# A graph network on one core: attention rows and message means stored by row block, and the output projection issued ahead of the scores

## What was changed

`e_attn` and `m_mean` are written by VectorE grouped by row block: slot 4p + j goes to column 128j + p, so neighbouring elements of the write lie 512 bytes apart. The inputs are read in the order in which they lie. `project_out` and `project_update` then take 128 neighbouring columns as the stationary operand. In TensorE's loop over the layers' steps, `project_out(v - 11)` moves from behind `project_value` to ahead of `score_heads`.

```diff
+        by_slot = lambda t: t.rearrange("f (p j) -> f p j", j=R)
+        by_block = lambda t: t.rearrange("f (j p) -> f p j", j=R)
         by_row = lambda t, j: t.rearrange("f (p j) -> f j p", j=R)[:, j, :]
...
-                            mm = pe.matmul(o, by_row(m_mean[n % 2][:, :], j), w_upc[:, 1, :], start=False,
+                            mm = pe.matmul(o, m_mean[n % 2][:, j * P:(j + 1) * P], w_upc[:, 1, :], start=False,
...
-                        mm = pe.matmul(blocks(X)[:, j, :], by_row(e_attn[:, :], j), wo[:, l, :], start=True,
+                        mm = pe.matmul(blocks(X)[:, j, :], e_attn[:, j * P:(j + 1) * P], wo[:, l, :], start=True,
                                        stop=True)
...
                 project_query(v - 2)
+                project_out(v - 11)
                 score_heads(v - 3)
                 project_value(v - 4)
-                project_out(v - 11)
                 expand(v - 4)
...
-                    dve.tensor_tensor(m_mean[q][:, :], m_sum[q][:, :], m_share[q][:, :], ALU.mult
-                                      ).then_inc(m["mean"], 1)
+                    dve.tensor_tensor(by_block(m_mean[q][:, :]), by_slot(m_sum[q][:, :]), by_slot(m_share[q][:, :]),
+                                      ALU.mult).then_inc(m["mean"], 1)
...
-                    dve.tensor_tensor(e_attn[:, :], e_sum[k % 2][:, :], e_rinv[:, :], ALU.mult).then_inc(a["attn"], 1)
+                    dve.tensor_tensor(by_block(e_attn[:, :]), by_slot(e_sum[k % 2][:, :]), by_slot(e_rinv[:, :]),
+                                      ALU.mult).then_inc(a["attn"], 1)
```

## The computation

```python
# block 0: messages
msg = relu(concat([x[src], edge_attr]) @ W_msg + b_msg)
mean_msg = segment_sum(msg, dst, n) / maximum(counts, 1)[:, None]
h = concat([x, mean_msg]) @ W_upd + b_upd          # then a layernorm, + x, relu
...
# block 1: h = x @ Wemb, and then for each of 3 layers
Q, K, V = h @ Wq[l] + bq[l], h @ Wk[l] + bk[l], h @ Wv[l] + bv[l]    # (n, 8, 16)
score = exp(clip(einsum('ehd,ehd->eh', K[src], Q[dst]) / scale, -5, 5))
wV = segment_sum(V[src] * score[:, :, None], dst)
z = segment_sum(score, dst)
attn = (wV / (z[:, :, None] + 1e-06)).reshape(n, D)
h = layernorm(h + attn @ Wo[l] + bo[l])
h = layernorm(h + relu(h @ W1[l] + b1[l]) @ W2[l] + b2[l])
```

## Baseline

| what | value |
| --- | --- |
| time, median of 3 runs | 3341.28 us |
| the profiled execution: time, span | 3336.97 us, 3335.2 us |
| TensorE matmul, weight load: busy | 2906.6 us (87%), 2152.1 us (65%) |
| VectorE, ScalarE, GpSimd: busy | 2814.1 us (84%), 2554.9 us (77%), 2298.5 us (69%) |
| L1050, `e_attn` stationary: 600 weight loads, 600 matmuls, medians | 329 ns, 397 ns |
| L904, `m_mean` stationary: 200 weight loads, 200 matmuls, medians | 320 ns, 396 ns |
| L1775, VectorE writes `e_attn`: 75, median | 679 ns |
| L1679, VectorE writes `m_mean`: 25, median | 674 ns |
| L1095, `n_relu` stationary: 2952 weight loads, 2952 matmuls, means | 191 ns, 275 ns |

### Its profile

How to read it: one execution, slowest core, us unless ns; L and a number is a source line. 1 busy time by engine, 2 the same in 40 slices (tenths; PEclk the granted TensorE clock), 3 DMA queues, 4 the chain that set the end, 5 groups by cost and what they waited for, 6 DMA issues and landing times.

```text
span 3335.2 us, 62762 instructions
## 1 busy us (share of the span) xinstructions
PE 2906.6 (87%) x16863; PEld 2152.1 (65%) x16863; DVE 2814.1 (84%) x7962; ACT 2554.9 (77%) x5795; POOL 2298.5 (69%) x1958
## 2 busy tenths in 40 slices
PE   7967787888878999999999999999999999999920
PEld 2326676767766677777777777777776767666710
DVE  8879999999996888888877888888889999999920
ACT  1548898898898888888888888888887887777710
POOL 2665676667205888888758888888568888777576
PEclk9989999999999999999999999999999999999965
DMA  2034565455434333333334333333355445445432
GB/s 88 2 77 152 164 191 176 152 172 158 141 124 135 105 112 110 116 107 119 99 112 129 107 106 114 108 118 107 105 156 150 147 146 155 144 144 150 127 104 78
DMA packets 270700, 417.52 MB, mean 125 GB/s; under 512 B 87484, under 2 KB 92493, under 8 KB 269606
## 3 DMA queue, kind: packets, MB, share of 16 engines
q1 hardware_dynamic: 231974, 349.26, 33.2%
q0 software_dynamic: 38400, 64.48, 7.5%
HBM read 244.16 MB, written 170.76 MB: 124 GB/s over the span
## 4 chain that ended last, share of the span: by engine, by line
PE 39%; DVE 30%; issue 15%; ACT 6%; DMA 4%; POOL 3%; SPq 2%; DVEq 1%; POOLq 0%; ACTq 0%
PE ps L1077 12%; DVE x_bn L335 6%; PE ps L1096 5%; PE ps L1095 5%; PE ps L1050 4%; DVE n_bn L335 4%; DVE n_norm L1833 4%; DVE x_sum L1559 3%; PE ps L1094 3%; DVE x_out L1575 2%; PE ps L1033 2%; POOL sorted_tab L672 2%; DVE x_sum L1569 2%; PE ps L1064 2%; SPq L604 2%
## 5 line engine op out<-in xcount | busy, mean ns | idle before, releaser
L762 POOL TENSOR_TENSOR n_scaled<-n_norm,g_rows 128x512 f32<-128x512 f32 x369 | 481.2, 1304 | 402.0 <-DVE n_norm L1833 398.4
L1077 PE MATMUL ps<-n_T,w 128*128 128x512 f32 x1476 | 704.0, 599 | 13.0 <-ACT n_relu L1319 12.6
L767 POOL TENSOR_TENSOR n_out<-n_scaled,c_rows 128x512 f32<-128x512 f32 x369 | 542.0, 1469 | 102.3 <-POOL n_scaled L762 102.3
L1296 ACT ACTIVATE n_norm<-n_in,n_sh,n_rs 128x128 f32<-128x128 f32 x1476 | 603.9, 482 | 0.0
L1095 PE MATMUL ps<-w,n_relu 128*128 128x128 f32 x2952 | 570.7, 275 | 0.0
L1096 PE MATMUL ps<-w,n_relu 128*128 128x128 f32 x2952 | 570.7, 275 | 0.0
L1319 ACT ACTIVATE n_relu<-ps,folded 128x512 f32<-128x512 f32 x738 | 462.3, 678 | 88.1 <-PE ps L1077 87.4
L1833 DVE TENSOR_SCALAR n_norm<-ps,n_bn,n_rs 128x128 f32<-128x128 f32 x1476 | 504.3, 404 | 13.5
L1095 PEld LDWEIGHTS ps<-w,n_relu 128*128 128x128 f32 x2952 | 445.8, 191 | 106.0 <-issue 106.0
L1077 PEld LDWEIGHTS ps<-n_T,w 128*128 128x128 f32 x1476 | 263.2, 191 | 325.9 <-issue 325.3
L1096 PEld LDWEIGHTS ps<-w,n_relu 128*128 128x128 f32 x2952 | 448.2, 192 | 0.0
(11 more groups left out here) (217 smaller groups left out, 6298.5 us busy)
## 6 DMA issues: line engine op xcount, KB each, us to landing
n_in<-h_tab SPq DMA_DIRECT2D x294, 256.0 KB, 2.7
h_tab<-n_out SPq DMA_DIRECT2D x246, 256.0 KB, 3.2
x_tab<-x_out SPq DMA_DIRECT2D x123, 256.0 KB, 4.1
h_tab<-h_out SPq DMA_DIRECT2D x123, 256.0 KB, 3.3
n_add<-x_tab SPq DMA_DIRECT2D x123, 256.0 KB, 3.1
x_in<-in_x SPq DMA_DIRECT2D x97, 256.0 KB, 4.0
out<-n_out SPq DMA_DIRECT2D x97, 256.0 KB, 2.6
e_rinv<-inv_tab SPq DMA_DIRECT2D x600, 32.0 KB
```

The source lines that it names most:

```text
L762: pool.tensor_tensor(out=n_scaled[q][:, :, :], in0=n_norm2[q][:, :, :], in1=wide(g2_rows[:, l, :]), op=ALU.mult).then_inc(f["scaled"], 1)
L767: ins = pool.tensor_tensor(out=n_out[q][:, :, :], in0=n_scaled[q][:, :, :], in1=wide(c_rows[:, l, :]), op=ALU.add)
L1077: mm = pe.matmul(bank(1 + k), w1[:, l, k * P:(k + 1) * P], n_T[r % 4][:, :], start=True, stop=True)
L1296: ins = act.activation(n_norm[r % 4][:, j, :], n_in[r % 8][:, j, :], ACT.Identity, bias=n_sh[q][:, j:j + 1], scale=n_rs[q][:, j:j + 1])
```

## Forecast, written ahead of the run

TensorE was taken to bound the three layer passes, VectorE the update stage. Projection 64 us plus filled wait 27 us gave at most 91 us; three quarters, 68 us, were counted: 3341 - 68 = 3273 us, range 3248 to 3308.

## On the chip

The kernel now needs 1.4% less time.

The changed kernel takes 3294.49 us (median of 4 runs, 3292.44 to 3299.5) against 3341.57 us for the one before (3340.19 to 3343.04): 47.1 us less, ratio 0.9862, 95% interval 0.985 to 0.9874. The forecast was 3273 us, so the direction and the range held, while the gain was 21 us smaller than forecast.

A forecast was written before the change was run, and what follows sets the result against it.

The forecast's parts named there:

- The wait for e_kq: Layers: the projection, moved ahead of the scores, fills TensorE's 26.7 us of waits for e_kq; up to 27 us less.
- Faster weight loads: Output projection on TensorE in the layers: eight unstrided passes save 0.86 us per chunk, 75 x 0.86 = 64 us.
- The ceiling of 91 us: Upper bound of the gain: 64 us from the shorter projection plus 27 us from the filled wait.
- The write on VectorE: VectorE writes e_attn with a stride of 512 bytes; it was expected to stay near its 0.68 us.
- a write at half rate: Rival: e_attn and m_mean take 0.68 us more each; about 3358 us or more; chance of slower 0.03.
- the quarter taken off the ceiling: Three quarters of 91 us counted, 68 us, for VectorE's 7% slack in the last layer and waits on other engines.
- The update stage: First stage, bound by VectorE (724 of 750 us): TensorE's saving of 21 us is off the path and gives nothing.
- VectorE in the last layer: Last layer: VectorE has only 7% of slack, one reason for counting three quarters of the upper bound.

## Afterwards

### Why the prediction was right in direction and range, and its gain too large

**The main cause of the measured 47 us (3341.57 to 3294.49, ratio 0.9862)** is TensorE's path through the projection of the attention rows, in two parts of about equal size. The new place of the projection alone, with the old layout, gave 3311.08 us; the new layout alone, in the old order, gave 3315.98 us. In the layers they save 25.6 and 29.5 us, 55.1 together, against 52.2 for the whole change there; the update stage gives 9 us back. (These come from one profiled execution of each kernel; the one before was 4.6 us shorter than its median, so that 52.2 less 9.4 makes 43 and not 47.)

**The wait for e_kq: right, size right.** The prediction put up to 27 us on the scores' wait for VectorE's e_kq, which the projection would fill, and said that the later scores cost nothing. Moving the projection alone cut that wait from 26.7 to 0.6 us and the layers by 25.6 us (by the medians the kernel took 31.9 us less).

**Faster weight loads: right, size right on TensorE.** The prediction read 0.86 us per chunk from passes at 0.217 us against 0.11. The eight loads and matmuls fell to 192 and 275 ns each, just as those of the unstrided contraction (191 and 275), one such group of eight spans 1.06 us in place of 1.90, and with VectorE's write also left plain the layers gained 66.5 us in all. The ceiling of 91 us was never reached, as the next two points say.

**The write on VectorE: wrong, and the step that failed.** The prediction expected `e_attn` to stay near 0.68 us and kept a write at half rate only as the road to a slower kernel. It took 1.07 us in the median and never less than 1.046, and `m_mean` 1.05. Leaving out only the regrouping of both writes, so that the projections take the rows in another order, brought 3274.37 us, 20 us less, 14 of them in the layers. That this lies within 2 us of the forecast is in part luck, since the quarter taken off the ceiling was a guess. The kernel still didn't become slower: TensorE's saving of 0.86 us per chunk is larger than the 0.39 us added, and even with the projection left in its old place the new layout took 3315.98 us.

**The update stage: forecast as nothing, in truth a loss.** That TensorE's 21 us there are off the path was right: VectorE is busy 726 of 750 us, and with the faster projections but plain writes the last `m_mean` started at 929.5 us, against 929.0 before. For the same reason the dearer write is on the path. With it the last `m_mean` started at 935.7 us, 6.7 later than before, three quarters of the 24 x 0.38 = 9 us added up to there, and the layers began 9.4 us later. The other 2.7 us lie behind the last `m_mean` and aren't isolated.

**VectorE in the last layer: right in kind, and roughly counted.** The prediction had TensorE end the path in all three layers, and took a quarter of the ceiling off for VectorE's small slack in the last one and for other waits. In the last layer VectorE adds x1 to every tile, and the distance of two chunks fell only by 0.31 us, against 0.85 in the first two layers; the new layout alone left it where it was (25.11 to 25.13 us). Before the change the chain of waits passes the projection there for each of some 22 chunks, after it never: the addition on VectorE stands in its place, 57 us of the chain in 560 against 32. With the addition left out of both kernels the distance fell by 0.67 us, and the whole change was worth 55.3 us (3323.88 to 3268.63) in place of 47.1. So the addition takes about 8 us of the gain (in the layers the traces say 62.4 us against 52.2), and the dearer write about 14. With the 52.2 us measured in the layers that makes some 74 of the 91, if the two add up, which no run tested. The remaining 17 us aren't isolated. More than half of them lie in the last layer: with the writes left plain the distance fell by 1.08 us in the first two layers, of a ceiling of 0.86 + 27 / 75 = 1.22, and by 0.44 in the last. What the traces show besides is that TensorE after the change waits 18.7 us ahead of turning the edge rows, for an addition of VectorE, and that the chain runs less over TensorE (27% in place of 39%) and more over ScalarE (14% in place of 6%).

### What to carry to other kernels

A stride that is taken away from the engine on the path is paid where it goes: price the strided write on the other engine (here 0.39 us per 128x512 float32 for the output, and 0.43 for both inputs in its place) and ask in each stage separately which engine sets the end, because the same layout, with the old order, gained 0.54 us per chunk in the first two layers, where TensorE did, gained nothing in the last, where VectorE and its queue took part, and cost 0.3 in the update stage, where VectorE did. Work that is ready early is worth moving into a wait even if nothing gets shorter: it gave as much here as the faster loads. Where the chain before alternates between two engines, a ceiling read from one of them can be too high, since the other one can take over before it is reached: here 52 of 91 us came.

### What the runs showed of the hardware

A strided tensor_tensor of 128x512 float32 on VectorE costs 1.6 times a plain one (1070 and 1104 ns against 679), whether one output is written at a step of 512 bytes or two inputs are read at one of 16.

Part of VectorE's busy time is waiting. `n_sh` computes 4 elements per partition and takes 161 ns at its shortest, but its mean is 620 ns before and 714 after, and instances beside GpSimd's `n_scaled` end with it (timeline, after):

```profile
2013.70 1.28 POOL L764 TENSOR_TENSOR n_scaled<-n_norm,g_rows 128x512 f32<-128x512 f32 x1
...
2013.78 1.23 DVE L1813 SCALAR_TENSOR_TENSOR n_sh<-n_bn,n_rs 128x4 f32<-128x4 f32 x1
```

The first ends at 2014.98 us, the second at 2015.01. Between 1150 and 3150 us the traces show 131 instances over 0.5 us before and 188 after, and every one of them ends within 0.1 us of the end of a tensor_tensor on GpSimd. Over 369 instances the mean rose by 94 ns, 35 us more of VectorE's busy time, nearly as much as the strided writes added (75 x 0.39 + 25 x 0.38 = 39 us). The Trainium skill (SBUF — State Buffer, "Who interferes with whom") says that a VectorE instruction with two SBUF inputs contends with a GpSimd instruction that reads SBUF; `n_sh` has two such inputs, and the trace agrees. The rise doesn't come from the strided write: with both writes left plain the mean is still 704 ns, and the kernel is 20 us faster. How much of it is on the path wasn't tried.
